# QR factor and sign pivots by panels of 16 columns

## What was changed

The factor is reduced by 4 panels of 16 columns. In a panel, the 16 x 16 diagonal block is spread to all partitions by one product; 16 steps then run on VectorE alone, on the panel in PSUM (17 rows of 16: the block and the partition's own row). Between panels two transposes, a copy and products with the kept rows bring the next panel up to date. The pivots are done in the same way, on 128 partitions. Three panels lie over the opening and attention 0, the fourth, the fixing products and the pivots over the experts. Both kinds of products for nobody in the beats of attention 0 are dropped. The row maxima run less far ahead, `R_BEAT` goes from 10 to 12, and three small loads are issued later.

```diff
-FIXES = 5
-FIX_AT = (54, 56, 58, 60, 62)
+PB = 16
+PANELS = D // PB
+D_AT, OWN_AT, PRODUCT_AT = 0, PB * PB, PB * PB + PB
+FIXES = 4
+STEP_SLOTS = 0.72
 NORM_PARTS = 3
 GATE_AT = 4
 CENTER_AT = ((E - 1, 0, 0), (E - 1, 0, 1), (E - 1, 1, 0))
-R_BEAT = 10
+R_BEAT = 12
...
+    def steps(what, k, first, *places):
+        for i, place in enumerate(places):
+            put(place, "step", what, k, first + i)
+
+    def hand_on(what, k, turned, updated, spread):
+        put(turned, "turn_panel", what, k)
+        put(turned, "keep_rows", what, k)
+        put(updated, "update", what, k)
+        put(updated, "mask", what, k + 1)
+        put(spread, "spread", what, k + 1)
+
+    def beat(b):
+        return "beat", 0, b
+
     put(("pre", 0), "gram", 0)
-    for j, place in enumerate(places):
-        put(place, "step", j)
-    for i, beat in enumerate(FIX_AT):
-        put(("beat", 0, beat), "fix", i)
+    put(("pre", 0), "mask", "qr", 0)
+    put(("pre", 0), "spread", "qr", 0)
+    steps("qr", 0, 0, *[("pre", 0)] * 2, *[("start", i) for i in range(4)], *[("bounce", 0)] * 6, *[beat(b) for b in (4, 6, 8, 10)])
+    hand_on("qr", 0, beat(11), beat(12), beat(14))
+    steps("qr", 1, 0, *[beat(15 + 23 * i // PB) for i in range(PB)])
+    hand_on("qr", 1, beat(39), beat(40), beat(42))
+    steps("qr", 2, 0, *[beat(43 + 20 * i // PB) for i in range(PB)])
+    hand_on("qr", 2, beat(63), ("tail", 0), ("tail", 1))
 
     hidden_places = []
     for e in range(E):
         hidden_places += [("fc1", e, m) for m in range(MH)]
-        hidden_places += [("fc2", e, t, k) for t in range(TB) for k in range(3)] if e < E - 1 else [("fc2", e, 0, 0)]
-    chain = [("pivot", j) for j in range(D)] + [("turn", k) for k in range(TURNS)]
-    for i, item in enumerate(chain):
-        put(hidden_places[(i + 1) * len(hidden_places) // len(chain) - 1], *item)
+        hidden_places += [("fc2", e, t, k) for t in range(TB if e < E - 1 else 2) for k in range(3)]
+    hidden_places.pop()
+    at = [0.0]
+
+    def later(slots):
+        place = hidden_places[int(at[0])]
+        at[0] += slots
+        return place
+
+    steps("qr", 3, 0, *[later(STEP_SLOTS) for _ in range(PB)])
+    for i in range(FIXES):
+        at[0] = int(at[0]) + 1
+        put(later(0), "fix", i + 1)
+    put(later(1), "mask", "lu", 0)
+    put(later(0), "spread", "lu", 0)
+    for k in range(PANELS):
+        steps("lu", k, 0, *[later(STEP_SLOTS) for _ in range(PB)])
+        if k < PANELS - 1:
+            at[0] = int(at[0]) + 1
+            hand_on("lu", k, later(1), later(1), later(0))
+    for k in range(TURNS):
+        put(later(1), "turn", k)
...
-    ahead, lead = per - 1, per + per // 2
+    ahead, lead = per - 1, per + per // 4
     if beat < 0:
         return ahead
-    return min(per * NG, ahead + 1 + beat + min(3 * (beat + 1) // 4, lead - ahead))
+    return min(per * NG, ahead + 1 + beat + min((beat + 1) // 2, lead - ahead))
...
...
                 bank = open_bank(pe, (l, "S", beat), beat % (3 if l else 2))
-                if l == 0:
-                    mmul(bank, kT[:, 0, 0, 0:P], kT[:, 0, 1, :], start=True, stop=True)
...
+                pe.wait_ge(*on("first_constants_loaded"))
+                mmul(bank[0:D, PRODUCT_AT:PRODUCT_AT + D], eye[0:D, 0:D], eye[0:D, 0:D], start=True, stop=True)
+                pe.wait_ge(*on("columns_loaded"))
                 for c in range(NC3):
-                    done = mmul(bank[0:D, 0:D], v_c[:, c, :], v_c[:, c, :], start=(c == 0), stop=(c == NC3 - 1))
-                done.then_inc(*bank_filled(("gram", i)))
-
...
+                    done = mmul(bank[D:P, PRODUCT_AT:PRODUCT_AT + D], v_c[:, c, :], v_c[:, c, :], start=(c == 0), stop=(c == NC3 - 1))
+                done.then_inc(*bank_filled(("qr",)))
+
+            def spread(what, k):
+
+                if (what, k) == ("qr", 0):
+                    pe.wait_ge(*on("one_set"))
+                pe.wait_ge(*on("panel_masked", (what, k)))
+                if what == "qr":
+                    done = mmul(factor[:, D_AT:OWN_AT], one[D:P, :].to_broadcast([D, P]), masked[D:P, :], start=True, stop=True)
+                else:
+                    for half in (slice(0, D), slice(D, P)):
+                        done = mmul(factor[half, D_AT:OWN_AT], one[half, :].to_broadcast([D, D]), masked[half, :], start=True, stop=True)
+                done.then_inc(*sig("panel_spread", (what, k)))
+
+            def turn_panel(what, k):
+
+                pe.wait_ge(*on("panel_done", (what, k)))
+                columns = slice(0, (k + 1) * PB)
+                if what == "qr":
+                    nc.tensor.transpose(factor[columns, 0:D], inverted[D:P, columns], eye[D:P, D:P])
+                    done = nc.tensor.transpose(factor[columns, D:3 * D], scaled[:, columns], eye)
+                else:
+                    done = nc.tensor.transpose(factor[columns, 0:P], scaled[:, columns], eye)
+                done.then_inc(*sig("panel_turned", (what, k)))
+
+            def update(what, k):
+
+                pe.wait_ge(*on("panel_rows_kept", (what, k)))
+                rows, columns = slice(0, (k + 1) * PB), slice((k + 1) * PB, (k + 2) * PB)
+                own = factor[:, OWN_AT:OWN_AT + PB]
+                if what == "qr":
+                    mmul(own, eye, unreduced[:, columns], start=True, stop=False)
+                    done = mmul(own, rows_kept[rows, D:3 * D], rows_kept[rows, columns], start=False, stop=True)
+                else:
+                    right = slice(D + columns.start, D + columns.stop)
+                    for half, others in ((slice(0, D), right), (slice(D, P), columns)):
+                        mmul(own[half, :], eye[:, half], unreduced[:, columns], start=True, stop=False)
+                        done = mmul(own[half, :], rows_kept[rows, half], rows_kept[rows, others], start=False, stop=True)
+                done.then_inc(*sig("panel_made", (what, k + 1)))
 
...
...
-                    if l == 0 and beat >= DENSE_FROM:
-                        product_for_nobody(beat)
...
-            for l in range(1, 3):
-                load_b2(l)
-            sp.dma_start(p_turned[:, :], dram["p_turned"]).then_inc(*dma("turned_columns_loaded"))
+            sp.dma_start(above_diagonal[:, :], dram["c_above"]).then_inc(*dma("above_diagonal_loaded"))
...
+            sp.wait_ge(*on("basis_turned"))
+            for l in range(1, 3):
+                load_b2(l)
...
+            factor = ps[:, HH_BANK, :]
+            panel = factor[:, 0:PRODUCT_AT].rearrange("p (r s) -> p r s", s=PB)
+            own = panel[:, PB, :]
+
             def gram_kept(i):
-                bank = filled(dve, "gram", 0)
-                v.tensor_copy(schur[:, 0:D], bank[0:D, 0:D]).then_inc(*read("gram", 0))
-                wait_read(dve, "gram", 0)
-                dve.sem_inc(*sig("schur_reduced", -1))
-
...
+                filled(dve, "qr")
+                lin_step(v.tensor_copy(unreduced[:, :], factor[:, PRODUCT_AT:PRODUCT_AT + D]))
+
+            def mask(what, k):
+
+                if k == 0:
+                    beside_next(v.tensor_copy(own, unreduced[:, 0:PB]))
+                else:
+                    dve.wait_ge(*on("panel_made", (what, k)))
+                rows = slice(D, P) if what == "qr" else slice(0, P)
+                n = rows.stop - rows.start
+                values = (own if k else unreduced[:, 0:PB])[rows, :]
+                step_seen(v.tensor_tensor(masked[rows, :].rearrange("p (r s) -> p r s", s=PB), values.unsqueeze(1).to_broadcast([n, PB, PB]),
+                                          twice[rows, k * PB:(k + 1) * PB].unsqueeze(2).to_broadcast([n, PB, PB]), ALU.mult),
+                          "panel_masked", (what, k))
+
+            def step(what, k, s):
+
+                if s == 0:
+                    dve.wait_ge(*on("panel_spread", (what, k)))
+                last = s == PB - 1
+                at = inverse[:, s:s + 1]
+                if what == "lu":
+                    y, p = panel[:, s, s:s + 1], pivots[:, k * PB + s:k * PB + s + 1]
+                    lin_step(v.tensor_scalar(p, y, -0.5, y, ALU.is_ge, ALU.add))
+                    if not (last and k == PANELS - 1):
+                        lin_step(v.reciprocal(at, p))
+                elif not (last and k == PANELS - 1):
+                    lin_step(v.reciprocal(at, panel[:, s, s:s + 1]))
+                if not last:
+                    rows, columns = PB - s, PB - 1 - s
+                    product = masked[:, 0:rows * columns].rearrange("p (r c) -> p r c", c=columns)
+                    rest, row, column = panel[:, s + 1:PB + 1, s + 1:PB], panel[:, s, s + 1:PB], panel[:, s + 1:PB + 1, s]
+                    if what == "lu":
+                        lin_step(v.tensor_scalar(weights[:, 0:columns], row, at, None, ALU.mult))
+                    else:
+                        lin_step(v.scalar_tensor_tensor(out=weights[:, 0:columns], in0=at.to_broadcast([P, columns]), scalar=1e37, in1=row,
```

(106 more changed lines are left out.)

85 lines of the change are left out of this document (20 added, 65 removed).

## The program it belongs to

```python
def _L1_cond_ref(x, cond, P, W, b):
    def _rotation(cond, W, b):
        v = silu(cond) @ W.T + b              # fills a skew matrix A, 64 x 64
        return expm(A)
    U, _ = jnp.linalg.qr(P)
    R = _rotation(cond, W, b)
    z = jnp.einsum('btn,nd->btd', x, U)
    z_rot = jnp.einsum('btd,bde->bte', z, R)
    return x + jnp.einsum('btd,nd->btn', z_rot - z, U)
```

## Baseline

| what | value |
|---|---|
| time, median of 3 runs | 689.46 us (687.35 to 690.84) |
| profiled execution, its own time | 689.79 us |
| span of its slowest core (spans 672.4 to 688.0 us) | 688.0 us |
| TensorE products busy | 575.9 us (84%) |
| VectorE busy | 394.2 us (57%) |
| ScalarE busy | 271.3 us (39%) |
| GpSimd busy | 181.5 us (26%) |
| chain that ended last | TensorE 51%, VectorE 25%, DMA 8%, ScalarE 7%, issue 6% |

### One profiled run, no edit

The page is one execution under the profiler, slowest core; times in us unless marked ns, Lnnn a source line. Parts: engine busy times, 40 slices in busy tenths (PEclk is TensorE's granted clock), DMA queues, the critical chain, the costliest instruction groups (busy, mean ns, idle before and its releaser), DMA issues.

```text
span 688.0 us, 9379 instructions; the slowest of 8 cores (672.4 to 688.0 us)
## 1 busy us (share of the span) xinstructions
PE 575.9 (84%) x3208; PEld 392.8 (57%) x3208; DVE 394.2 (57%) x1091; ACT 271.3 (39%) x431; POOL 181.5 (26%) x175
## 2 busy tenths in 40 slices
PE   4768489889998999899998895378999998667887
PEld 2445243445665677687776774254444687454467
DVE  5578556664435555767658647569661534557431
ACT  6401134333425434606326222204686370415733
POOL 2400033200013352634616314001331161203513
PEclk9968869998999999999999999579999999969999
DMA  7670851100312020331702300456220430452100
GB/s 186 163 199 7 163 121 43 48 24 23 110 33 88 0 79 1 98 118 35 217 1 72 95 12 8 125 169 133 71 62 19 124 95 12 127 149 62 44 1 19
DMA packets 28749, 54.28 MB, mean 79 GB/s; under 512 B 3578, under 2 KB 15262, under 8 KB 28702
## 3 DMA queue, kind: packets, MB, share of 16 engines
q1 hardware_dynamic: 27676, 51.97, 28.1%
q10 hardware_dynamic: 1026, 1.71, 0.9%
HBM read 45.47 MB, written 7.37 MB: 77 GB/s over the span
## 4 chain that ended last, share of the span: by engine, by line
PE 51%; DVE 25%; DMA 8%; ACT 7%; issue 6%; SPq 2%; DVEq 1%; POOL 0%; ACTq 0%
PE ps L591 6%; DVE mx L1501 4%; PE ps L571 4%; PE ps L478 4%; PE ps L538 3%; PE ps L479 3%; PE ps L480 3%; PE ps L622 3%; PE ps L850 3%; PE ps L852 2%; PE ps L851 2%; PE ps L564 2%; DMA qT<-xhat 2%; DMA kT<-parts 2%; DMA stage<-in_L_w 2%
## 5 line engine op out<-in xcount | busy, mean ns | idle before, releaser
L1501 DVE TENSOR_REDUCE mx<-ps 128x1 f32<-128x512 f32 x160 | 103.8, 686 | 50.2 <-PE ps L538 42.0
L1334 ACT ACTIVATE pT<-ps 128x512 f32<-128x512 f32 x160 | 90.4, 597 | 104.2 <-PE ps L571 98.9
L1159 POOL TENSOR_TENSOR w_l<-stage,w_h 128x1152 fp32r<-128x1152 f32 (+1 forms) x21 | 49.9, 2380 | 201.5 <-ACT w_h L1277 201.5
L1165 POOL TENSOR_TENSOR hid_l<-hid,hid_h 128x512 fp32r<-128x512 f32 (+1 forms) x54 | 66.6, 1234 | 111.7 <-ACT hid_h L1372 111.0
L538 PE MATMUL ps<-kT,qT 128*128 128x512 f32 x160 | 69.6, 467 | 24.6 <-DMA kT<-parts 22.2
L571 PE MATMUL ps<-qT,kT 128*128 128x512 f32 (+1 forms) x192 | 67.3, 392 | 5.2 <-DMA qT<-xhat 4.3
L850 PE MATMUL ps<-w_h,hid_h 128*128 128x288 f32 x198 | 64.0, 323 | 2.2 <-DVE w_l L1472 2.2
L1370 ACT ACTIVATE hid<-ps,b 128x512 f32<-128x512 f32 (+1 forms) x54 | 35.1, 649 | 71.7 <-PE ps L482 71.7
L852 PE MATMUL ps<-w_h,hid_l 128*128 128x288 f32 x198 | 59.4, 300 | 0.0
L851 PE MATMUL ps<-w_l,hid_h 128*128 128x288 f32 x198 | 59.4, 300 | 0.0
L591 PE MATMUL ps<-pT,vals 128*32 128x512 f32 (+1 forms) x384 | 56.4, 562 | 1.9 <-ACT pT L1334 1.5
(11 more groups left out here) (256 smaller groups left out, 1062.6 us busy)
## 6 DMA issues: line engine op xcount, KB each, us to landing
stage<-in_L_w SPq DMA_DIRECT2D x24, 576.0 KB, 4.4
mod_columns<-in_mod_columns SPq DMA_DIRECT2D x6, 864.0 KB, 8.3
kT<-parts SPq DMA_DIRECT2D x12, 288.0 KB
stage<-in_L_w_qkv SPq DMA_DIRECT2D x6, 432.0 KB, 3.6
stage<-in_L_w SPq DMA_DIRECT2D x6, 432.0 KB, 4.8
qT<-parts SPq DMA_DIRECT2D x8, 288.0 KB
stage<-in_w_skew SPq DMA_DIRECT2D x6, 384.0 KB, 4.0
mod_gate<-in_mod_gate SPq DMA_DIRECT2D x6, 324.0 KB, 10.1
```

Source lines behind the costliest of these rows:

```text
L1165: gp.tensor_tensor(hid_l[:, m, 0:n], hid[m % 3][:, 0:n], hid_h[:, m, 0:n].bitcast(F32), ALU.subtract).then_inc(*sig("hidden_low", (l, e, m)))
L1334: run(pT[:, step % 2, j * N:(j + 1) * N], bank, ACT.Exp, scale=SCALE).then_inc(*read(l, "S", beat))
L1501: v.tensor_reduce(mx[g % 2][:, t * G + j:t * G + j + 1], bank, AX_X, ALU.max).then_inc(*read(l, "M", k))
```

## Measured

The edit cost 4.0% of the run time.

The changed kernel takes 716.12 us (median of 4 runs, 715.9 to 717.28), the kernel before beside it 688.47 us (4 runs, 687.35 to 690.84). The ratio is 1.040, with a 95% interval of 1.037 to 1.043: slower by 4%. The mean of the eight cores' spans went from 680.6 to 705.2 us. The ratios here leave out slow runs, in which the cores of one die show a lower clock than the others, while the medians are of all runs.

What follows compares the result with a forecast made beforehand. TensorE was taken to bound both changed stretches before, VectorE attention 0's loop and the experts after. Savings of 24 us (attention 0), 3 (opening) and 9 (experts) summed to 36 us, giving 653 us, range 636 to 673.

Steps and rivals of the forecast that it cites:

- Opening, 3 us saved: Opening: fewer steps among the first maxima were to give 3 us.
- Attention 0, 24 us saved, because its loop falls to VectorE at about 95 us: Attention 0: panel steps 36 us, maxima 34, hand-offs, spreading and softmax sums 25; about 95 for some 125; 24 counted saved.
- A panel step takes 0.9 us, a pivot step 1.25 with gaps, where one took 0.83 before: VectorE: panel step of four operations 0.9 us, 1.0 with gaps; experts' pivot step from 0.83 to 1.25 over 64 steps, 27 us.
- VectorE rises from 145 to about 200 us in the experts: Experts: longer pivot steps (27 us) and moved-in factor steps, fixing and hand-offs (some 33 us) raise VectorE to about 200 us.
- So it becomes the bound and only 9 us come back: Experts, of about 213 us: VectorE at about 200 us becomes the bound, so only 9 us are saved.
- 24 us of TensorE products and waits leave the experts: Experts: 128 factor products of 19.4 us and the 5.1 us before them go, 24 us of about 213.
- its way to a slower kernel: Experts and attention 0: VectorE's full in-order chain stalls TensorE at hand-offs, products run at 1.2 GHz; about 700 us; slower 0.06.
- Nothing was counted for attention 1 and 2: Attention 1 and 2: the sum has terms only for attention 0, the opening and the experts (24 + 3 + 9).

## Review

### Why the prediction was wrong

The forecast was 653 us, and the kernel took 716.1 us, against 688.5 before. The main cause: VectorE got 41 us more work in the experts (166 to 207 us busy, mean of the cores, from the last exponential of attention 0 to the first of attention 1), and that stretch took 38 us longer (268.1 to 306.3 us). The kernel before, with two reductions that nobody needs behind each pivot and otherwise unchanged, had VectorE busy 43 us more there; its experts took 306.0 us, and the whole 727.0 us. With the wide operations of the changed kernel's pivot steps left out, VectorE was busy 28 us less and the stretch was 31 us shorter. Another 18 us lost are the changed lead and beat of the row maxima in attention 1 and 2; with these alone put back the kernel took 698.1 us. Against these losses stand 33 us saved in the opening and attention 0.

- **Opening, 3 us saved:** right, 3.5 us (61.3 to 57.8).
- **Attention 0, 24 us saved, because its loop falls to VectorE at about 95 us:** 29.4 us were saved, and the stretch took 98.6 us, but the step behind it is not borne out, and the near hit is in part luck. VectorE was busy 70 us there, not 95: the panel steps took 28 us on core 0 (36 forecast), the maxima 34 (34), all else 9 (25). TensorE was busy 74 us. The clock stayed at about 0.9. How the saving divides between the dropped products and the panels was not tried.
- **A panel step takes 0.9 us, a pivot step 1.25 with gaps, where one took 0.83 before:** the sizes are right. A pivot step's operations take 260, 249, 226, 221 and 164 ns, 1.12 us and the gaps. But 1.25 has the gaps in it and 0.83 has not: the pivots' busy time grew from 55 to 69 us on core 0, by 14 us and not by 27. For an fp32 addition of two tensors the Trainium skill, "VectorE: DVE Perf Modes", in the section on the TRN2 errata, states (N + 151) / 0.96 ns. By that, an estimate for 240 elements is 407 ns; the trace agrees, with 0.40 us for the product of a first step.
- **VectorE rises from 145 to about 200 us in the experts:** it rose from 166 to 207 us in the stretch as it is cut here, which has the rotation in it. The forecast took 68% busy from one window of 40 us; over the whole stretch it was 62%. So the added load was smaller than forecast, 41 us for 55, and its price was larger.
- **"So it becomes the bound and only 9 us come back":** this step failed; the experts took 38 us more. It took the longer of two busy times for the length of the stretch. Both engines work through lists in order and wait for each other many times in each expert: for the second layer's low weights, for the products of the matrix exponential's chain, for the hand-offs between panels. On core 0 TensorE was busy 234 us and VectorE 208, and neither sets the 304 us. About each microsecond of added VectorE work was paid: +43 us busy gave +38, -28 gave -31, and the fourth panel and the fixing moved to attention 0 (18 us less of VectorE in the experts, 16 more in attention 0) gave -24 us in the experts and +22 in attention 0. VectorE's idle time was thus no room. Part of it is waiting for TensorE: 22.5 us at the pivots' products alone in the kernel before. That the low parts of the weights stand behind pivot steps in VectorE's list made the longest wait, 9.9 us; the same work in another order was not tried.
- **24 us of TensorE products and waits leave the experts:** the products left, the time did not. TensorE was busy 234 us after against 231 before on the same core, with 60 products fewer, and half clock, 1.2 GHz, was granted for 79 instead of 41 us. The prediction had this as its way to a slower kernel (about 700 us): a full VectorE makes TensorE wait at each hand-off, its products then run at half clock, and attention 0 suffers too. It gave a slower kernel 6 in 100. The full VectorE and the clock came, but the hand-offs were the small part (with the three between the pivot panels left out, the experts took 6.5 us less), and attention 0 gained.
- **Nothing was counted for attention 1 and 2:** this failed too, a miss of 19 us (62.4 to 70.4 and 38.5 to 49.7 us). The lead and the beat are shared by all three attentions. They were in the diff, and their price was not asked for in the stretches where nothing else changed.
- **What the load does not explain:** with the pivots put back to rows behind the fourth panel, VectorE was 19 us less busy than in the changed kernel (189 us) and the experts still took 320 us, 14 us more. With the fourth panel and the fixing back in attention 0 and the pivots by panels, VectorE was busy just as long, 189 us, and the experts took 282. So where the work stands and how often the engines must meet count beside its sum. Waits in both directions and the lower clock go with the 320 us; their shares are open.

### What to carry to other kernels

Two in-order engines that meet often can share one path: price added work on the second engine at its full duration, as it came out here, unless the trace shows it ahead of the first at each meeting, and do not count its idle share as room. A cheap test of such a plan is to add the same amount of useless work to the old kernel at the same place; here that gave the size of the loss (306.0 us for 306.3) with no panel in the kernel, though with other waits. When a diff changes a schedule constant that several stages share, look at each stage that reads it, above all those that the change is not about.

### What the runs showed of the hardware

- TensorE's clock followed the pauses. In the experts' stretch half clock was granted for 38 to 41 us before and 79 to 99 us after, over the eight cores, and for 61 to 89 us in the kernel before with the useless reductions. In attention 0, with the fourth panel and the fixing laid over it as well, the mean granted clock went from 0.89 to 0.80 and the same beats took 22% longer (98.1 to 119.9 us), which includes the waits themselves.
- A third value of the granted clock, 0.81, appeared for long stretches on some cores and not on others. In the profiled run of the changed kernel cores 2 to 5 had it for 47 to 56 us of the experts' stretch, near its end, and for 81 to 86 us from there over attention 1, which took 71.9 to 74.4 us on them and 67.4 to 69.7 us on the other four; core 4, the slowest, shows it here (two stretches of 20 us in attention 1):

```profile
480.00:500.00 20.00, 18.61 (x79) 9.04 (x77) 10.74 (x19) 11.66 (x20) 4.62 (x4) 0.81 0.40 109
500.00:520.00 20.00, 18.14 (x89) 9.95 (x87) 12.38 (x22) 12.85 (x23) 7.67 (x4) 0.81 0.10 31
```

  The profiles of the kernel before and of the changed kernel with the lead and beat put back in attention 1 and 2 have none of it, and the experts' mean was the same with and without it (306.3 and 306.2 us), so it does not carry the experts' loss. What sets it off was not tried. The Trainium skill, "TensorE: Matmul & The Clock Gate", in the section "Seeing it yourself", describes a limiter that takes a whole die to 13/16 of the clock while three or more of its cores run dense products. The value agrees.
- A VectorE operation of 144 elements on the low weights took 2.65 us once and 0.74 us the next time; the shortest of its kind took 0.31 us. The first began 0.11 us behind a GpSimd operation of 2.60 us on the weights, the second in the middle of the next such one (2.61 us), and each ended about 0.16 us after the GpSimd operation did. That VectorE waited for GpSimd is read from these times; it was not tried.
